# A two-layer attention and expert kernel: order of the first loads, place of one clearing, and one weight load cut in eight

## The edit

ScalarE's queue issues the first weights only when the first part of x has landed. GpSimd clears `v0` after VectorE has scaled the four tiles of the first turn, not right after the power. `wo1` is loaded in eight parts of 256 KB, one behind each of eight blocks' loads and stores, and its user waits for all eight. The first of them now stands behind the store of block 0, which waits for the same copy that the single load waited for.

```diff
@@ project (TensorE)
                 if pp == 0:
-                    pe.wait_ge(wo1_loaded, 16)
+                    pe.wait_ge(wo1_loaded, 16 * PAIR1)
@@ SyncE's queue
             for b in range(NB0):
-                if b == 2:
-                    sp.wait_ge(y_copied, 1)
-                    sp.dma_start(weights[:, W1O:WCOLS], A["wo1"]).then_inc(wo1_loaded, 16)
                 if b + RINGX < NB0:
                     load_block(b + RINGX)
                 if b >= 2:
                     store_block(b - 2)
+                if 2 <= b < 2 + PAIR1:
+                    a = 2 * (b - 2) * D
+                    sp.dma_start(weights[:, W1O + a:W1O + a + 2 * D], A["wo1"][:, a:a + 2 * D]).then_inc(wo1_loaded, 16)
@@ GpSimd
             norm0.pool_all(pool, 0)
+            pool.wait_ge(norm0.xn_ready.sem, norm0.xn_ready.at(0, CT))
             pool.memset(v0, 0.0).then_inc(pow_rows, 1)
@@ ScalarE
+            act.wait_ge(x_first, 16)
             act.dma_start(weights[:, W0Q:W0F], A["w0"]).then_inc(w0_loaded, 16)
             norm0.act_all(act, 0)
```

## The computation

```python
x = L0_attn_hidden_states
xn = _layernorm(x, axis=-1)
s = _L0_attn_ref(xn, wq, bq, wk, bk, wv, bv, wo, bo)        # 32 heads of 8, causal softmax
g = _silu(_L0_ffn_ref(xn, Wr, Wg, Wu, Wd, Wsg, Wsu, Wsd))   # 8 experts, 2 per token, one shared
x = x + s * g
xn = _layernorm(x, axis=-1)
s = _L1_attn_ref(xn, Wq, Wk, Wv, Wg, Wo, Ws1, Ws2, bs2, g_norm_weight)  # 16 heads of 128; ends in o_g @ Wo.T
g = _silu(_L1_ffn_ref(xn, ...))                             # 16 experts, 4 per token, one shared
x = x + s * g
```

## The kernel as it stood

| what | value |
|---|---|
| time, median of 3 runs (lowest to highest) | 1906.38 us (1905.06 to 1911.1) |
| profiled execution: own time, span | 1910.86 us, 1909.0 us |
| TensorE matmul busy, granted clock over the span | 1774.0 us (93%), 0.974 |
| VectorE, ScalarE, GpSimd busy | 1268.0, 908.8, 857.1 us |
| first part of x: 512 KB, issue to landing | 6.8 us |
| first weights `w0`: 1024 KB, issue to landing | 6.0 us |
| rest of x: 1536 KB, issued at 10.15 us, to landing | 10.8 us |
| `wo1`: 2048 KB, issued at 375.5 us, to landing | 8.6 us |
| load of one block of rows from `xg`: 128 KB | issued about every 2.5 us |
| GB/s moved in each microsecond from 0 to 14 us | 0, 22, 75, 400, 429, 386, 342, 305, 366, 376, 344, 173, 94, 38 |
| GB/s moved in each microsecond from 14 to 33 us | 77, 275, 374, 388, 331, 142, 29, 0, 0, 0, 0, 129, 358, 313, 277, 301, 348, 297, 74 |

### One profiled run, no edit

One profiled execution on the slowest core, in us unless ns is written; L12 is line 12 of the kernel. 1 busy time (PEld: TensorE's weight loads), 2 busy tenths in 40 slices (PEclk: granted clock), 3 DMA queues, 4 the chain that ended last, 5 costly groups with the idle time before them and its releaser, 6 DMA issues.

```text
span 1909.0 us, 34158 instructions
## 1 busy us (share of the span) xinstructions
PE 1774.0 (93%) x11310; PEld 1403.9 (74%) x11310; DVE 1268.0 (66%) x2787; ACT 908.8 (48%) x2986; POOL 857.1 (45%) x943
## 2 busy tenths in 40 slices
PE   5999989899879999999999999999999998999976
PEld 3666666577657877888878888788888885777644
DVE  4888898634576788877667667667666763444456
ACT  2777777534334444454545544444444443444322
POOL 2011014200565655666767667667676761000255
PEclk8999999999999999999999999999999998999988
DMA  6874543232420000000000000000001233333333
GB/s 218 276 256 142 204 134 114 93 113 89 163 89 7 1 12 2 4 3 14 22 13 18 20 15 20 15 12 23 13 12 45 84 106 117 108 106 106 100 113 110
DMA packets 103684, 148.39 MB, mean 78 GB/s; under 512 B 11776, under 2 KB 84608, under 8 KB 100960
## 3 DMA queue, kind: packets, MB, share of 16 engines
q1 hardware_dynamic: 94160, 119.94, 19.5%
q0 software_dynamic: 9216, 25.18, 3.9%
q10 hardware_dynamic: 144, 1.05, 0.1%
HBM read 81.64 MB, written 64.49 MB: 77 GB/s over the span
## 4 chain that ended last, share of the span: by engine, by line
PE 78%; DVE 10%; issue 5%; POOL 3%; ACT 2%; DMA 2%; another core or an unknown queue 0%; SPq 0%; DVEq 0%; ACTq 0%; POOLq 0%
PE ps L1419 12%; PE ps L1434 9%; PE ps L1506 5%; PE ps L1952 5%; PE ps L1460 5%; PE ps L705 4%; PE ps L1448 3%; PE ps L1447 3%; PE ps L1446 3%; PE ps L959 2%; PE ps L1441 2%; PE ps L1969 2%; PE ps L1971 2%; PE ps L724 2%; PE ps L1980 2%
## 5 line engine op out<-in xcount | busy, mean ns | idle before, releaser
L1419 PE MATMUL ps<-work,weights 128*128 128x256 f32 x1024 | 248.9, 386 | 1.2 <-DVE work L1692 1.1
L1434 PE MATMUL ps<-split 128*128 128x512 f32 x768 | 227.7, 418 | 0.0
L1419 PEld LDWEIGHTS ps<-work,weights 128*128 128x128 f32 x1024 | 186.8, 192 | 23.9 <-DVE work L1692 1.7
L1834 POOL TENSOR_TENSOR work<-work,rope 128x512 f32<-128x512 f32 x128 | 164.7, 1287 | 54.0 <-ACT work L1607 54.0
L2147 POOL DMA_INDIRECT work<-yg,work x64 | 62.8, 982 | 243.8 <-DMA yg<-work 207.6
L1840 POOL TENSOR_TENSOR work<-work 128x512 f32<-128x512 f32 x128 | 164.5, 1285 | 5.0
L1434 PEld LDWEIGHTS ps<-split 128*128 128x128 f32 x768 | 130.7, 190 | 24.8
L827 DVE COPY work<-ps 128x384 f32<-128x384 f32 x256 | 129.7, 547 | 19.8 <-PE ps L705 19.5
L810 ACT ACTIVATE work<-ps,work 128x128 f32<-128x128 f32 x256 | 94.5, 369 | 84.3 <-DVE work L907 73.6
L705 PE MATMUL ps<-ident,work 128*128 128x128 f32 x768 | 115.0, 281 | 17.5 <-DVE work L827 15.6
L1506 PE MATMUL ps<-weights,work 128*128 128x256 f32 x512 | 124.7, 388 | 2.5 <-ACT work L1663 2.5
(11 more groups left out here) (240 smaller groups left out, 4458.6 us busy)
## 6 DMA issues: line engine op xcount, KB each, us to landing
heads_by_part<-split SPq DMA_DIRECT2D x64, 256.0 KB, 3.9
split<-heads_by_part SPq DMA_DIRECT2D x64, 256.0 KB
work<-xg SPq DMA_DIRECT2D x118, 128.0 KB
yg<-work SPq DMA_DIRECT2D x118, 128.0 KB, 1.7
xg<-work SPq DMA_DIRECT2D x13, 1024.0 KB, 5.9
weights<-in_w SPq DMA_DIRECT2D x8, 1024.0 KB, 6.2
weights<-in_f SPq DMA_DIRECT2D x8, 1024.0 KB, 5.1
weights<-in_f SPq DMA_DIRECT2D x8, 608.0 KB, 4.7
```

The lines of the kernel that those rows point to most:

```text
L1419: last = pe.matmul(ps[:, 2, which * SEQ:(which + 1) * SEQ], w1(h, (which * KC + kc) * P, P), xT[:, kc, :], start=kc == 0, stop=kc == KC - 1)
L1434: last = pe.matmul(ps[:, 3, :], x1_split[:, xp, kc, c * P:(c + 1) * P], w_vg[:, n % 2, wp, kc, :], start=i == 0, stop=i == KC * len(TERMS) ...
L1834: pool.tensor_tensor(qk[:, h % 4, :, :], raw[:, h % 2, :, :], rope[:, 0, :].unsqueeze(1).broadcast_to([P, 2, SEQ]), ALU.mult).then_inc(rot ...
```

## Measured

The kernel needs nearly the same time, 0.48% less.

| | before | after |
|---|---|---|
| median of 13 runs each, taken beside each other (lowest to highest) | 1909.38 us (1904.01 to 1916.54) | 1897.81 us (1896.3 to 1907.15) |
| ratio after / before, 95% interval | | 0.9952 [0.9937, 0.9967] |
| profiled execution: own time, span | 1910.86, 1909.0 us | 1896.83, 1895.0 us |
| TensorE matmul busy, granted clock | 1774.0 us, 0.974 | 1768.4 us, 0.975 |

The change made the kernel faster. By the interval it is worth 6.3 to 12.0 us (0.33 to 0.63% of 1909.38), 9.2 us at its middle; the medians lie 11.6 us apart. The forecast was 11 us and 1895.4 us.

What follows compares the result with a forecast made beforehand. TensorE stands still at two places, so the path there runs through transfers and VectorE. Start 5 us plus blocks 6.0 us (4.2 + 1.8) gives 11 us less: 1895.4 us, range 1891 to 1900.5.

Steps and rivals of the forecast that it cites:

- Two places, one sum: Kernel start and blocks: both feed one serial path, so gains of 5 us and 6.0 us add to 11 us.
- x sent first: Start: x alone needs about 1.3 us of transfer and lands at 4.4 us, 3.2 us earlier.
- The first weights, held back: Start: first weights, issued at 4.4 us and 6.0 us on their way, should be in by 11 us.
- The clearing: Start: with GpSimd's clearing behind the four scalings, their 4.55 us become 1.6 us or less; 3.0 us go.
- Not all of it lasts: Start: of 6.2 us, 5 us stay, as the first projected halves' queue carries x until about 21 us.
- The weights in parts: Blocks: 256 KB parts need 1.1 us each, loads run ahead, nothing waits; TensorE's 4.19 us idling goes.
- The forecast's opposite: Blocks: each of eight parts costs 1.1 + 1.8 us, 23 us for 11 won, about 1918 us; slower 0.03.
- 1.8 us for the slow block behind the wait: Blocks: the block after the wait takes 4.25 us against 2.49 us for the next; removing the wait gains 1.8 us.

Runs made afterwards that it cites:

- the second trace: The changed kernel, unchanged, traced once more: span 1898.5 us, against 1895.0 us in its first trace.

## Afterwards

### Why the prediction was right, and which of its terms were off

The main cause: the old kernel stood still twice on a serial path, and the change removed both waits. At the start, x landed 2.8 us earlier (4.77 for 7.55 us) and the scaling of four tiles took 1.38 us instead of 4.55. In the blocks, TensorE's idle time of 4.19 us on one load was gone. The means of two traces of each kernel are 36.2 and 31.2 us for the start of the attention's first scores, and 100.1 and 94.2 us for the stretch of the blocks' first matmuls, from the first block to the last: 5.1 + 5.9 = 11.0 us. The time fell by 9.2 us (6.3 to 12.0; medians 1909.38 and 1897.81). The forecast time, 1895.4 us, is 2.4 us under that last median mainly because it started from a median of three runs, 1906.38 us, which was 3.0 us lower than that of thirteen.

- **Two places, one sum.** The forecast added 5 us and 6 us because both feed one serial path. With the changed start alone, the weights again in one load, the kernel was 0.3% faster than before (ratio 0.9970 [0.9952, 0.9988]), with the weights in parts alone, the start as before, 0.22% (0.9978 [0.9962, 0.9994]), with both 0.48%. They add up within their intervals.
- **x sent first.** The forecast had x at 4.4 us, from 0.5 MB at the 400 GB/s that moved when both loads shared the engines; it landed at 4.77. The size was 0.4 us off. With this order alone, the clearing in its old place, the projection began at 15.43 us for 18.29. In the old kernel both loads were issued at 0.74 us, and the larger one landed first: from 3 to 6 us the weights' queue moved 1.05 MB in 132 packets, some 8 KB each, and the queue with x 0.17 MB in 163, some 1 KB each. The page "DMA: Bandwidth & Descriptors" of the Trainium skill says, in "Queues, rings and completion order", that each DMA engine takes turns between queues, a packet at a time. The trace agrees: the two queues moved nearly as many packets each, and x had the small ones.
- **The first weights, held back.** The forecast had them in by 11 us. They landed 6.7 us after an issue at 4.77, at 11.5 us, and the transposed x was ready at 12.2. So 0.7 us was left, and in the second trace 0.2 us (11.9 and 12.1); had they taken a microsecond longer, part of the gain would have gone.
- **The clearing.** The forecast gave 3.0 us for taking it off the scaling; it was 3.17. With the clearing alone put back, x landed early all the same, the scaling took 4.55 us again and the projection began 3.09 us later. One scaling of 3586 ns was held until the clearing was over; the other three took 0.4 us. The page "SBUF — State Buffer" of the Trainium skill says, in "SBUF: two separate sides", that a VectorE instruction in a mode that uses two ports and a GpSimd instruction exclude each other: the first to start has the shared pair of ports for its whole length. The trace fits that: the clearing began 0.07 us ahead of that scaling, which ended 0.16 us after the clearing. After the change a copy of VectorE began 0.01 us ahead of the clearing, and the clearing took 3.73 us for 3.50.
- **Not all of it lasts.** The forecast took 6.2 us at the projection and kept 5, since the first projected halves of queries and keys leave on a queue that still carries the rest of x. The projection gained 5.95 us; the first scores gained 5.1, 5.8 in one trace and 4.4 in the other against the old kernel's two (36.34 and 36.14, then 30.58 and 31.76). The halves' stores were issued 5.95 us earlier, from 18.1 us on, while the rest of x landed at 22.4 us, and at 23.6 in the second trace; the last store landed 4.58 us after its issue, and 5.82 us in the second trace, for 4.00 before. That fits the forecast's reason, but no run took the rest of x away, so it isn't shown.
- **The weights in parts.** The forecast put the wait down to the 2 MB that stand ahead of a block's load. The wait is the time that a block's load needs behind the weights, less the lead with which it was issued. In the old kernel that was 8.6 us for a lead of 4.2; the load had been held back for a copy and then stood behind 2 MB. With the same 2 MB behind that load instead, the next load had a lead of 6.25 us and needed 7.6, and TensorE idled 1.21 us. In eight parts no block waited. The forecast priced a part of 256 KB at 1.1 us, an eighth of the whole; in the trace a part landed 3.2 us after its issue (median of the eight). That miss cost nothing, since the load behind a part was issued 6.24 us ahead of its use. So 2.5 to 3.0 us of the wait went by the new order (4.19 or 3.72 to 1.21), the last 1.2 us by the cutting. The forecast's opposite, eight small waits with slow blocks, did not occur: the blocks were 2.49 us apart.
- **The term that wasn't firm: 1.8 us for the slow block behind the wait.** In both traces of the old kernel the granted clock fell to half behind the wait, and the wait's surroundings cost 6.1 and 5.7 us. With the weights put back whole into the changed kernel the wait was 3.72 us as well, the clock stayed at 1.00, and the cost was 3.9 us. The forecast booked 1.8 us as a fixed price of the wait; it is a price that was paid in two traces of three.
- **What isn't explained.** The spans of the two traces of the old kernel differ by 6.7 us, those of the new by 3.5. Of the 6.7 us, 4.2 lie in the first layer's attention (from the first scores to the first block 332.8 and 337.0 us), where the granted clock between 50 and 70 us was 1.00 in one trace and 0.90 to 0.93 in the other. The eight output matmuls ahead of the blocks took 3.65 and 3.58 us in the old kernel, at the lower clock, and 1.99 us with the parts alone, although the two programs are the same up to there, and 1.99 us in every other trace too. So the traces in which the clock fell behind the wait are those in which it was low ahead of the blocks as well. In the mean the spans of the two kernels' traces lie 15.6 us apart, 4.6 more than the two places give. The change alters no code of these stretches; why the clock fell there in some traces stays open.

### What to carry to other kernels

Ask of each transfer on a busy queue which transfer stands behind it and how far ahead of its use that one is issued; a large load costs its landing time less that lead, so first move it behind the urgent load, then cut it until nothing waits. At a kernel's start, let what the first instruction needs travel alone, and check that what was held back still lands before its own use. Look at one engine's long instruction for another that sits beside it: a group's mean of 1.2 us hid one of 3.6 and three of 0.4.

### What the runs showed of the hardware that was not expected

- The same wait of TensorE, 3.72 us, behind 5 us with the same matmul work at the full clock (4.24 and 4.23 us), left the granted clock at 1.00 in one trace and was followed by the lower of its two levels, 1.2 of 2.4 GHz, in another; there a pair of matmuls of the block's second product took 1.06 us instead of 0.59.
- A VectorE scaling in float32 beside a GpSimd clearing doesn't slow down in proportion: in every trace where the clearing began first, it did not end until the clearing had ended (3584 to 3586 ns for 0.4 us of work).
- Executions of one kernel spread over about 12 us (1904.01 to 1916.54), as much as the whole change is worth, so that halves of it were sized by stretches of the traces rather than by total times.
